# Eight cores, a convolution, attention and a mixture of experts: the widening of the probabilities on VectorE, a bias matmul of 128 rows, one more image by the moments operation, a new order

## The chip, the cores and the metric

The program runs on the 8 cores of one Trainium2 chip, each core with its own engines: TensorE (PE), VectorE (DVE), ScalarE (ACT), GpSimd (POOL) and SyncE (SP), which issues the DMAs. The metric is the device time of the slowest core in microseconds; a run's time is one number, and a kernel is given as the median of several runs. A profile shows one execution, core by core; where nothing else is said, the rows here are of core 4, the slowest in it.

## The reference, cut to what matters

The input x is (32, 128, 28, 28). After the convolutions each image is 784 tokens of 128 channels.

```python
out = conv3x3(binarize(x), binarize(w1))
out = clip(batchnorm_train(out, gamma1, beta1), -1, 1)   # statistics over all 32 images
out = conv3x3(binarize(out), binarize(w2)) + x
x = clip(batchnorm_train(out, gamma2, beta2), -1, 1)     # again over all 32 images
t = tokens(x)                                            # (32, 784, 128)
u = layernorm(t)                                         # attention on u
h = tanh((u @ Wt)[:, :, None] + (u @ Wx)[:, None] + bh)
e = h @ Wa + ba;  only j in [i - 16, i + 16) kept
t = t + softmax(e) @ u
v = layernorm(t)                                         # mixture of 8 experts, two per token
p = softmax(v @ router_w.T);  top 2, weights normalised -> combine (N, 8)
moe = v
for e in range(8):
    moe = moe + combine[:, e:e+1] * (gelu(v @ w1[e] + b1[e]) @ w2[e] + b2[e])
t = t + moe
```

## The kernel before

Each core holds a copy of the whole program. It runs both convolutions for all 32 images, its own four first, since the batch norms need statistics over all of them; the rest it does for its own four images alone. These are cut into two batches b (halves of 392 tokens) of four images j; such a half of an image is a chain, n = 4b + j, so there are eight chains, each with eight experts.

**The convolution.** Images run in 16 pairs g; the nine taps of a pair's two images are matmuls. For the second batch norm every image's sum and sum of squares is needed. Of pair 0's and the last pair's images four half-image moments come from VectorE's moments operation (`half_moments`, L990); the other images' squares are summed by ScalarE (`residual_squares`, L759) and their sums by VectorE as a by-product of the residual additions (`low_residual` L1092, `high_residual` L1084). VectorE brings these into the form of moments (L1028 to L1041, the last of which waits for ScalarE's squares) and aggregates them (L1046); GpSimd takes the root (L675), and `bnneg` (L1122) closes the batch norm.

**The front.** Per batch and image: batch norm (ScalarE L842 or VectorE L1150), clip (VectorE L1155), turning of the windows into token rows on TensorE (L1401), squares on ScalarE (`square_windows`, L849), sums and variances on VectorE (`window_sum` L1158, `window_var` L1161), the reciprocal root on GpSimd (`window_rstd`, L709), `normalise` on VectorE (L1164). Then queries and keys (L1414, L1423), scaled by VectorE (`scale_queries` L1172, `scale_keys` L1180) and put where the additions read them (ScalarE `put_queries`, L858). The 8 additions of queries and keys of a batch (`add`, L532) run on VectorE, but for numbers 2 and 5, which GpSimd runs; each feeds a tanh of 128 x 1568 on ScalarE (L862) and eight `score` matmuls (L1446), and a ring of buffers lets an addition start only when an older score matmul has read its buffer. The softmax over the band follows on VectorE and ScalarE in parts: batch 0 in four parts of one image, batch 1 in one part (band L1193, band_max L1199, subtract_max L1202, exp L872, sum L1205, inverse L1208, divide L1211).

**The widening.** `widen` (L721) spreads a chain's probabilities, 32 columns in the frame of the band, over 128 columns, so that a transpose and a matmul can use them: a product of two tiles of 112 x 512 values in SBUF, into one of two buffers `wide`. It stands on GpSimd. TensorE's `turn_probs` (L1468) waits for it and frees the buffer of two chains ago.

**The experts.** Per chain: probabilities times values (L1480), `add_values` (L1215), layer norm over turned tokens (`turn_t1` L1492 to L1495, t1 statistics L1222 to L1232, rstd on GpSimd L730), the router (logits L1510, top two, weights: L1245 to L1279), `turn_weights` (L1518). ScalarE copies the combine weights twice (`keep_weights`): as fp32 `cT` (L910) and as fp16 `cTh` of 24 rows (L913). SP writes `cT` to DRAM and reads it back broadcast to 128 partitions (`spread_weights`). Per expert: `up` (three fp16 matmuls, L1533 to L1535), gelu (L930), `weigh` (VectorE multiplies by the broadcast weights, L1289), `down` (one fp32 matmul, L1558, or three fp16 ones, L1552 to L1555, for 18 of the 64). All eight `down` of a chain sum in one bank, and ahead of the first one the bias enters it by a matmul of its own (L1544) of `b2hl` and `cTh`: 24 rows, eight biases in three fp16 pieces. `finish` (L1301) adds the chain's result.

**The order.** No scheduler runs on the chip. The table ORDER lists all 718 steps as "name b j"; each engine walks through the table and emits its own steps, so each engine's program is that order cut to it, and the engines wait for each other by semaphores. GpSimd's program is short: rstds, its additions, `low_w1` and `low_w2` (the low parts of the fp16 weights, L703 and L706), the widenings.

## Time and profile before

| | before |
|---|---|
| median of 3 runs | 288.49 us (287.87 to 288.78) |
| the profiled execution's own time | 287.23 us |
| its span, slowest core (4) | 285.5 us, so 1.7 us lie around it |
| spans of the eight cores | 282.2 to 285.5 us |
| TensorE busy on core 4 | 258.2 us (90%) |
| VectorE | 243.8 us (85%) |
| ScalarE | 209.6 us (73%) |
| GpSimd | 58.4 us (20%) |

In a timeline each line gives the start in us, the duration, the engine, the source line, the operation, output and inputs by name and shape, the number of like instructions in a row, and in brackets how long the engine had been idle before and what ended that. Starts of neighbours on one engine can lie up to 0.1 us ahead of the end of the one before. psA, psW, psX and psF are PSUM banks, "arena" is the large SBUF buffer from which most tiles are cut.

### The profile page before, as it was taken

How to read it: one execution, taken by the hardware profiler on the slowest of the kernel's cores; microseconds unless marked ns; L12 is line 12 of the kernel's file. 1: busy time of each engine (PE TensorE's matmuls, PEld its weight loads, DVE VectorE, ACT ScalarE, POOL GpSimd, SP SyncE). 2: the span in 40 equal slices, each digit the busy share in tenths (PEclk: the TensorE clock that was granted, in tenths of full speed). 3: DMA queues.
4: the chain of work that ended last, by engine and by line, in shares of the span. 5: the costliest groups of instructions: out<-in, count | busy, mean ns of one | idle time of the engine just before them, and what ended most of it. 6: DMA issues, size and time to landing. Idle time of an engine off the chain costs nothing.

```text
span 285.5 us, 5090 instructions; the slowest of 8 cores (282.2 to 285.5 us)
## 1 busy us (share of the span) xinstructions
PE 258.2 (90%) x1681; PEld 149.9 (53%) x1681; DVE 243.8 (85%) x609; ACT 209.6 (73%) x388; POOL 58.4 (20%) x75
## 2 busy tenths in 40 slices
PE   5799999997999999987669596979999999999995
PEld 2455555564555555545433251645665666665552
DVE  1489999998799999876999899887989889898785
ACT  1349999892579999998699589975647775776752
POOL 8300000005000000001575586311061210200000
PEclk9999999999999999999999999997999999999999
DMA  6999999200000000000000000071506346073470
GB/s 160 295 323 319 330 325 311 63 2 0 0 0 5 0 2 0 0 2 2 0 3 0 2 0 0 5 171 55 227 5 252 84 175 239 19 254 107 153 282 28
DMA packets 12202, 30.00 MB, mean 105 GB/s; under 512 B 2216, under 2 KB 6032, under 8 KB 12176
## 3 DMA queue, kind: packets, MB, share of 16 engines
...
## 4 chain that ended last, share of the span: by engine, by line
PE 60%; DVE 15%; ACT 10%; DMA 7%; issue 6%; POOL 2%; SPq 0%; DVEq 0%; ACTq 0%; POOLq 0%
PE psX L1558 12%; PE psA L1347 8%; PE psW L1347 6%; PE psF L1347 6%; PE psX L1347 6%; DMA arena<-in_x_dram 4%; DVE arena L532 4%; ACT arena L862 4%; DMA arena<-token_weights 2%; ACT arena L759 2%; PE psA L1533 2%; PE psX L1533 2%; PE psX L1535 2%; PE psX L1534 2%; PE psA L1534 2%
## 5 line engine op out<-in xcount | busy, mean ns | idle before, releaser
L759 ACT ACTIVATE arena<-arena 128x784 bf16<-128x784 f32 (+1 forms) x52 | 44.0, 847 | 0.4
L1289 DVE TENSOR_TENSOR arena<-arena 128x392 f32<-128x392 f32 x64 | 35.5, 586 | 5.2 <-PE psX L1558 2.7
L1558 PE MATMUL psX<-arena,w2f 128*128 128x392 f32 x92 | 39.2, 525 | 0.8 <-DVE arena L1289 0.7
L755 ACT ACTIVATE arena<-arena 128x784 f16<-128x784 f32 (+1 forms) x34 | 27.5, 810 | 0.4
L1347 PE MATMUL psW<-arena 128*128 128x392 f16 x144 | 25.8, 333 | 1.8 <-DVE arena L972 1.8
L1347 PE MATMUL psA<-arena 128*128 128x392 f16 x144 | 25.8, 332 | 1.6 <-DVE arena L972 1.6
L1347 PE MATMUL psX<-arena 128*128 128x392 f16 x144 | 25.8, 332 | 0.1
L1347 PE MATMUL psF<-arena 128*128 128x392 f16 x144 | 25.8, 332 | 0.0
L862 ACT ACTIVATE arena<-arena,bh 128x1568 f32<-128x1568 f32 x16 | 24.6, 1593 | 1.4 <-DVE arena L532 1.4
L675 POOL TENSOR_TENSOR bnv<-bnv,neg_half 128x1 f32<-128x1 f32 x2 | 1.2, 576 | 115.1 <-DVE bnv L1047 115.1
L930 ACT ACTIVATE arena<-psA,rwT 128x392 f32<-128x392 f32 x32 | 18.6, 580 | 4.0 <-PE psA L1535 3.7
L930 ACT ACTIVATE arena<-psX,rwT 128x392 f32<-128x392 f32 x32 | 18.6, 581 | 3.7 <-PE psX L1535 3.5
L730 POOL TENSOR_TENSOR arena<-arena,neg_half 98x4 f32<-98x4 f32 x8 | 9.5, 1194 | 55.8 <-DVE arena L1227 55.7
L1347 PEld LDWEIGHTS psW<-arena 128*128 128x128 f16 x144 | 13.9, 97 | 12.4 <-DVE arena L972 2.2
L1347 PEld LDWEIGHTS psA<-arena 128*128 128x128 f16 x144 | 13.9, 97 | 12.5 <-issue 1.8
L1558 PEld LDWEIGHTS psX<-arena,w2f 128*128 128x128 f32 x92 | 16.2, 196 | 7.1 <-issue 2.6
L1347 PEld LDWEIGHTS psX<-arena 128*128 128x128 f16 x144 | 13.9, 97 | 10.8 <-DVE arena L972 0.5
L1347 PEld LDWEIGHTS psF<-arena 128*128 128x128 f16 x144 | 14.0, 97 | 10.4
L1446 PE MATMUL psF<-arena,wa 128*32 128x392 f32 x128 | 13.4, 503 | 6.4 <-ACT arena L862 6.3
L972 DVE TENSOR_TENSOR arena<-arena 128x784 f16<-128x784 f16 x31 | 17.7, 572 | 0.6
L1084 DVE SCALAR_TENSOR_TENSOR arena<-arena 128x784 f32<-128x784 f32 x16 | 15.5, 970 | 1.0 <-ACT arena L749 1.0
L749 ACT ACTIVATE arena<-psA 128x784 f32<-128x784 f32 x8 | 6.6, 824 | 12.5 <-PE psA L1347 12.0
...
## 6 DMA issues: line engine op xcount, KB each, us to landing
...
```

The source lines that it names most:

```text
L532: return e.tensor_tensor(o_, q_, k_, ALU.add)
L755: a_.activation(halves_of(conv1[:, 2 * g + 1, :])[:, h0:h1], halves_of(rounded[:, g % 2, :])[:, h0:h1], ACT.Copy, bias=-ROUND_EVEN, accum_ ...
L759: return a_.activation(squares, v, ACT.Square, accum_out=sums[:, 1, n:n + 1])
L862: a_.activation(v, v, ACT.Tanh, bias=bh4[:, 0:1]).then_inc(s_tanh, 1)
L930: a_.activation(hidden[:, v % HIDDEN_RING, :], up[v % 2][:, 0:HALF], ACT.Gelu, bias=rwT[:, 1, j:j + 1], scale=1.0 / W_SCALE).then_inc(s_ge ...
L972: v_.tensor_tensor(img(pads[:, n % PAD_RING, :])[:, 1:1 + SIDE, 1:1 + SIDE], rows_of(bits[:, g % 2, 0:T]), rows_of(bits[:, g % 2, T:]), AL ...
L1084: v_.scalar_tensor_tensor(xres[:, n, :], rounded[:, g % 2, :], ROUND_EVEN, xres[:, n, :], ALU.subtract, ALU.add, accum_out=sums[:, 0, at:a ...
L1289: v_.tensor_tensor(weighed[:, v % WEIGHED_RING, :], hidden[:, v % HIDDEN_RING, :], spread[:, b % SPREAD_RING, j * HALF:(j + 1) * HALF], AL ...
L1347: ins = mm(dst[:, b, 0:HALF], cw[:, c, k * P:(k + 1) * P], pad[:, b * ROWS + k // 3:b * ROWS + k // 3 + ROWS, k % 3:k % 3 + SIDE], start=( ...
L1446: ins = mm(psF[COLS * c:COLS * (c + 1), 0, 0:HALF], w_, h[:, (BLOCKS * b + j) % RING, at_:at_ + HALF], start=(j == 0), stop=(j == BLOCKS - 1))
L1533: mm(dst, w1hl[:, 0, j, :], high, start=True, stop=False)
L1558: mm(acc[:, 0:HALF], w2f[:, j, :], weighed[:, v % WEIGHED_RING, :], start=False, stop=(j == EXPERTS - 1)).then_inc(s_down, 1)
```

## The change

Four things. `widen` moves from GpSimd to VectorE, with the same operands and the same waits. The bias matmul gets 128 rows in place of 24: `b2hl` and `cTh` are 128 rows tall, GpSimd fills both with zeros (`b2hl` among the constants, `cTh` among the fills behind the second batch norm's root), and ScalarE writes the upper 24 rows of `cTh` as before, the first time behind a wait for the fills. Of pair 13's first image the squares no longer come from ScalarE: VectorE takes its moments in two halves in the loop at pair 14. And ORDER is another permutation of the same 718 steps; its text is cut here to its first lines.

```diff
@@ -104,91 +104,91 @@
 ORDER = """
-    scale_w1 0 0, window_rstd 0 0, window_rstd 0 1, turn_windows 0 0, batch_norm 0 0, scale_w2 0 0, clip 0 0,
-    window_rstd 0 2, clip 0 1, batch_norm 0 1, batch_norm 0 2, batch_norm 0 3, clip 0 2, clip 0 3, turn_windows
...
+    low_w1 0 0, turn_windows 0 0, turn_windows 0 1, batch_norm 0 0, scale_w2 0 0, scale_w1 0 0, turn_windows 0
+    2, batch_norm 0 1, window_rstd 0 0, clip 0 0, window_rstd 0 1, clip 0 1, window_rstd 0 2, batch_norm 0 2,
...
 """
@@ -211,7 +211,7 @@
 CONST_LOADS = 20
-POOL_WA, POOL_PADS, POOL_IDENT, POOL_ALL = 1, 2, 6, 21
+POOL_WA, POOL_PADS, POOL_IDENT, POOL_ALL = 1, 2, 6, 22
 def build(nc, x, w1, w2, gamma1, beta1, gamma2, beta2, Wt, Wx, bh, Wa, ba, router_w,
@@ -271,7 +271,7 @@
         b2f = sb("b2f", [STACK, P])
         b2hi = sb("b2hi", [STACK, P], F16)
         b2low = sb("b2low", [STACK, P])
-        b2hl = sb("b2hl", [STACK, P], F16)
+        b2hl = sb("b2hl", [P, P], F16)
         b2rows = sb("b2rows", [STACK, 2])
         w1hl = sb("w1hl", [P, 2, EXPERTS, P], F16)
         w2f = sb("w2f", [P, EXPERTS, P])
@@ -279,8 +279,8 @@
         bnp = sb("bnp", [P, 4])
         bna = sb("bna", [P, 2, 2])
         bnv = sb("bnv", [P, 2, 5])
-        halves1, halves2 = 2 * (PAIRS - len(LOW_SUMMED)), 4
-        summed1, summed2 = PAIRS + len(LOW_SUMMED), IMAGES - 2
+        halves1, halves2 = 2 * (PAIRS - len(LOW_SUMMED)), 6
+        summed1, summed2 = PAIRS + len(LOW_SUMMED), IMAGES - 3
         stats = sb("stats", [P, halves1 * 6 + IMAGES * 3])
         moments = stats[:, halves1 * 6:].rearrange("p (m s) -> p m s", s=3)
         sums = sb("sums", [P, 2, IMAGES])
@@ -338,7 +338,7 @@
         rstd2, at = shared(arena, at, [TOK, 2, LT])
         xhl, at = shared(arena, at, [P, 2, 2 * HALF], F16)
         cT, at = shared(arena, at, [EXPERTS, 2, HALF])
-        cTh, at = shared(arena, at, [STACK, 2, HALF], F16)
+        cTh, at = shared(arena, at, [P, 2, HALF], F16)
         tw, at = shared(arena, at, [TOK, LT, STACK])
         tw_high, at = shared(arena, at, [TOK, LT * EXPERTS], F16)
         logits, at = shared(arena, at, [TOK, LT, EXPERTS])
@@ -472,7 +472,7 @@
         def sums_2(g, high):
-            return g if high else LAST + g
+            return g if high else LAST + g - (g == LAST - 1)
         def split_at(v):
@@ -651,6 +651,7 @@
                          allow_small_or_imprecise_dtypes=True))
+            link(g_.memset(b2hl[:, :], 0.0))
             link(g_.memset(b2rows[:, :], 1.0))
             link(g_.affine_select(out=b2rows[:, 0:1], in_=b2rows[:, 0:1], compare_op=ALU.is_gt, fill=0.0,
                                   base=2 * EXPERTS, pattern=[[0, 1]], channel_multiplier=-1))
@@ -681,13 +682,13 @@
             link(g_.tensor_tensor(b2low[:, :], b2f[:, :], b2hi[:, :], ALU.subtract))
             link(g_.tensor_tensor(b2f[:, :], b2hi[:, :], b2rows[:, 0:1].to_broadcast([STACK, P]), ALU.mult))
             link(g_.tensor_tensor(b2low[:, :], b2low[:, :], b2rows[:, 1:2].to_broadcast([STACK, P]), ALU.mult))
-            g_.tensor_tensor(b2hl[:, :], b2low[:, :], b2f[:, :], ALU.add).then_inc(s_fwok, 1)
+            g_.tensor_tensor(b2hl[0:STACK, :], b2low[:, :], b2f[:, :], ALU.add).then_inc(s_fwok, 1)
             g_.tensor_tensor(edges[:, :, :], edges[:, :, :], ba_t[:, 0:1].unsqueeze(2).to_broadcast([TILE, NT, BAND]),
                              ALU.add).then_inc(s_fwok, 1)
             bn_rstd(1)
             for v in (tokens[:, :, 0:EDGE], tokens[:, :, EDGE + T:], q4[:, 0:QPAD], q4[:, QPAD + HALF:],
-                      k4[:, 0:KPAD], k4[:, KPAD + HALF:], sc[:, 0:EDGE], sc[:, EDGE + HALF:]):
+                      k4[:, 0:KPAD], k4[:, KPAD + HALF:], sc[:, 0:EDGE], sc[:, EDGE + HALF:], cTh[:, :, :]):
                 ins = g_.memset(v, 0.0)
             ins.then_inc(s_stats, 1)
@@ -713,16 +714,6 @@
                     pool.wait_ge(s_k, b + 1)
                     pool.wait_ge(s_q4, b + 1)
                     qk_sum(g_, b, j).then_inc(s_add[1], 1)
-                if name == "widen":
-                    pool.wait_ge(s_prob, part_of(b, j))
-                    if n > 1:
-                        pool.wait_ge(s_wT, n - 1)
-                    reps = WIN // BAND
-                    g_.tensor_tensor(
-                        wide[:, n % 2, :].rearrange("p (i a r) -> p i a r", a=reps, r=BAND),
-                        prob_of(b)[:, j * HT:(j + 1) * HT, :].unsqueeze(2).to_broadcast([TILE, HT, reps, BAND]),
-                        band01[:, :].rearrange("p (a r) -> p a r", a=reps).unsqueeze(1)
-                        .to_broadcast([TILE, HT, reps, BAND]), ALU.mult).then_inc(s_wide, 1)
                 if name == "t1_rstd":
                     pool.wait_ge(s_var2, n + 1)
                     if n > 1:
@@ -822,7 +813,6 @@
                 round_high(1, LAST, side, side + 1)
                 keep_high(1, LAST, side, side + 1)
             residual_squares(LAST - 1, 1)
-            residual_squares(LAST - 2, 0)
             residual_squares(LAST - 1, 0)
             residual_squares(LAST, 1)
@@ -910,7 +900,9 @@
                     a_.activation(cT[:, n % 2, :], first_bank(n)[0:EXPERTS, 0:HALF], ACT.Copy).then_inc(s_cT, 1)
                     if n > 1:
                         act.wait_ge(s_down, EXPERTS * (n - 2) + 1)
-                    a_.activation(cTh[:, n % 2, :], first_bank(n)[0:STACK, 0:HALF], ACT.Copy).then_inc(s_cTh, 1)
+                    if n == 0:
+                        act.wait_ge(s_stats, 1)
+                    a_.activation(cTh[0:STACK, n % 2, :], first_bank(n)[0:STACK, 0:HALF], ACT.Copy).then_inc(s_cTh, 1)
                 if name == "high_w2":
                     act.wait_ge(s_w2ok, 1)
@@ -1090,7 +1082,7 @@
                 at = sums_2(g, 0)
                 r = halves_of(xres[:, 2 * g, :])[:, h0:h1]
                 v_.scalar_tensor_tensor(r, conv_ps[g % SLOTS_A][:, h0:h1, 0:HALF], 1.0, r, ALU.mult, ALU.add,
-                                        accum_out=sums[:, 0, at:at + 1] if 0 < g < LAST else None).then_inc(s_resid[0], h1 - h0)
+                                        accum_out=sums[:, 0, at:at + 1] if g not in (0, LAST - 2, LAST) else None).then_inc(s_resid[0], h1 - h0)
             for g in range(2):
                 bits_of_conv1(g)
@@ -1110,6 +1102,9 @@
                     entry[0] = halves1 - halves2
                     for side in range(2):
                         half_moments(s_resid[0], 2, xres[:, 0, :], side)
+                if g == LAST - 1:
+                    for side in range(2):
+                        half_moments(s_resid[0], 2 * LAST - 2, xres[:, 2 * (LAST - 2), :], side)
             for side in range(2):
                 low_residual(LAST, side, side + 1)
             half_moments(s_resid[0], 2 * LAST + 1, xres[:, 2 * LAST, :], 0)
@@ -1210,6 +1205,16 @@
                     after("inverse", count)
                     v_.tensor_tensor(prob_, prob_, pinv[:, rows_].unsqueeze(2).to_broadcast(full), ALU.mult).then_inc(s_prob, 1)
+                if name == "widen":
+                    dve.wait_ge(s_prob, part_of(b, j))
+                    if n > 1:
+                        dve.wait_ge(s_wT, n - 1)
+                    reps = WIN // BAND
+                    v_.tensor_tensor(
+                        wide[:, n % 2, :].rearrange("p (i a r) -> p i a r", a=reps, r=BAND),
+                        prob_of(b)[:, j * HT:(j + 1) * HT, :].unsqueeze(2).to_broadcast([TILE, HT, reps, BAND]),
+                        band01[:, :].rearrange("p (a r) -> p a r", a=reps).unsqueeze(1)
+                        .to_broadcast([TILE, HT, reps, BAND]), ALU.mult).then_inc(s_wide, 1)
                 if name == "add_values":
                     dve.wait_ge(s_pv, n + 1)
                     v_.tensor_tensor(half_of(j, b), second[:, 0:HALF],
```

On ScalarE, behind the close of the second batch norm, the front began so (L842 batch norms, L836 `high_w1`, L849 squares, L855 and L858 the first queries):

```order
L842 ACTIVATE arena<-arena,bnv 128x416 x2
L836 ACTIVATE w1hl<-w1f 128x1024
L849 ACTIVATE arena<-psA 128x512 x2
L849 ACTIVATE arena<-psW 128x512 x2
L842 ACTIVATE arena<-arena,bnv 128x368 x4
L855 ACTIVATE arena<-psX 128x408
L858 ACTIVATE psF<-arena 128x472
```

And after the change (the lines are L832, L826, L839, L909 `high_w2`, L845):

```order
L832 ACTIVATE arena<-arena,bnv 128x416
L826 ACTIVATE w1hl<-w1f 128x1024
L832 ACTIVATE arena<-arena,bnv 128x416
L832 ACTIVATE arena<-arena,bnv 128x368
L839 ACTIVATE arena<-psA 128x512
L832 ACTIVATE arena<-arena,bnv 128x368
L839 ACTIVATE arena<-psA 128x512
L839 ACTIVATE arena<-psW 128x512
L832 ACTIVATE arena<-arena,bnv 128x368 x2
L839 ACTIVATE arena<-psW 128x512
L839 ACTIVATE arena<-psA 128x512
L839 ACTIVATE arena<-psX 128x512
```

The third and fourth batch norm now stand ahead of the first square, and the other squares among the batch norms.

On VectorE, the second batch's additions (L532, x2 for two in a row) stood so; L1211 is `divide` 0 0, L1172 and L1180 scale queries and keys, L1215 is `add_values` 0 0:

```order
L1211 TENSOR_TENSOR arena<-arena 112x128
L1172 TENSOR_TENSOR arena<-psX,arena 128x392
L1180 TENSOR_TENSOR arena<-psF,arena 128x408
L1205 TENSOR_REDUCE arena<-arena 112x4
L532 TENSOR_TENSOR arena<-psX,arena 128x4x448 x2
L1193 TENSOR_TENSOR arena<-psF,edges 112x128
L1215 TENSOR_TENSOR arena<-psA,arena 128x392
L1199 TENSOR_REDUCE arena<-arena 112x4
L532 TENSOR_TENSOR arena<-psX,arena 128x4x416 x2
L1208 RECIPROCAL arena<-arena 112x4
```

And after the change (L1167 and L1175 scale queries and keys, L1206 is `divide`, L1213 `widen`, L1220 `add_values`):

```order
L1167 TENSOR_TENSOR arena<-psX,arena 128x392
L1206 TENSOR_TENSOR arena<-arena 112x128
L1175 TENSOR_TENSOR arena<-psF,arena 128x408
L1213 TENSOR_TENSOR arena<-arena,band 112x512
L532 TENSOR_TENSOR arena<-psX,arena 128x4x448 x2
L1206 TENSOR_TENSOR arena<-arena 112x128
L532 TENSOR_TENSOR arena<-psX,arena 128x4x416
L1213 TENSOR_TENSOR arena<-arena,band 112x512
L1220 TENSOR_TENSOR arena<-psA,arena 128x392
L1200 TENSOR_REDUCE arena<-arena 112x4
L532 TENSOR_TENSOR arena<-psX,arena 128x4x416
```

`widen` 0 0 came in ahead of the first of these additions, `divide` 0 1 between the second and the third, and `widen` 0 1 between the third and the fourth.

On TensorE, around the first chain's bias and first `down` (L1492 and L1493 are the end of `turn_t1` 0 2, L1544 the bias, L1558 `down`, L1518 `turn_weights` 0 1), before:

```order
L1492 MATMUL psW<-centre,arena 98x128
L1493 MATMUL psW<-centre,arena 98x128
L1544 MATMUL psX<-arena,b2hl 128x392
L1558 MATMUL psX<-arena,w2f 128x392 x3
L1518 MATMUL psW<-ident,arena 24x98 x4
L1558 MATMUL psX<-arena,w2f 128x392
L1533 MATMUL psA<-arena,w1hl 128x392
```

And after the change (L1538 to L1540 `up` 0 6, L1549 the bias, L1563 `down`, L1497 and L1498 the start of `turn_t1` 0 2):

```order
L1538 MATMUL psA<-arena,w1hl 128x392
L1539 MATMUL psA<-arena,w1hl 128x392
L1540 MATMUL psA<-arena,w1hl 128x392
L1549 MATMUL psX<-arena,b2hl 128x392
L1563 MATMUL psX<-arena,w2f 128x392 x2
L1497 MATMUL psW<-centre,arena 98x128
L1498 MATMUL psW<-centre,arena 98x128
```

`turn_t1` 0 2, and further down `up` 0 7 too, moved from ahead of the first `down` to behind it.

## Rows read from the trace of the kernel before

**Rows 1.** Table of windows: us; then PE, PEld, DVE, ACT, POOL busy; clock, DMA.

```profile
192.00:210.00 18.00, 17.06 (x91) 10.19 (x91) 14.88 (x48) 10.51 (x22) 2.93 (x3) 0.91 0.32 119
210.00:225.00 15.00, 14.99 (x100) 9.47 (x99) 12.56 (x38) 9.72 (x21) 5.97 (x5) 1.00 0.34 124
```

**Rows 2.** Timeline of VectorE, close of the second batch norm.

```profile
123.86 0.97 DVE L1092 SCALAR_TENSOR_TENSOR arena<-psF,arena 128x784 f32<-128x784 f32 x1 [1.51 <-PE psF L1356]
...
126.68 0.56 DVE L990 BATCH_NORM_STATS2 stats<-arena 128x6 f32<-128x392 f32 x1
...
129.29 0.20 DVE L1041 TENSOR_TENSOR stats<-sums,stats 128x30 f32<-128x30 f32 x1 [1.39 <-ACT arena L759]
...
131.52 0.15 DVE L1122 TENSOR_SCALAR bnv<-bnv 128x1 f32<-128x1 f32 x1
```

**Rows 3.** Timeline of ScalarE, the last sums of squares.

```profile
126.22 0.86 ACT L759 ACTIVATE arena<-arena 128x784 bf16<-128x784 f32 x1
...
127.27 0.86 ACT L759 ACTIVATE arena<-arena 128x784 bf16<-128x784 f32 x1
```

**Rows 4.** Timeline of VectorE, from the first addition to the first `weigh`.

```profile
143.09 7.28 DVE L532 TENSOR_TENSOR arena<-psF,arena 128x1664 f32<-128x1664 f32 x4 [0.22 <-ACT psF L858]
150.29 0.68 DVE L1158 TENSOR_REDUCE arena<-arena 128x4 f32<-128x512 f32 x1
...
163.73 3.96 DVE L532 TENSOR_TENSOR arena<-psX,arena 128x1792 f32<-128x1792 f32 x2
...
176.03 1.88 DVE L532 TENSOR_TENSOR arena<-psX,arena 128x1664 f32<-128x1664 f32 x1
...
192.19 1.52 DVE L1289 TENSOR_TENSOR arena<-arena 128x392 f32<-128x392 f32 x3 [0.89 <-DMA arena<-token_weights]
```

**Rows 5.** Timeline of ScalarE in the same stretch.

```profile
154.76 3.08 ACT L862 ACTIVATE arena<-arena,bh 128x1568 f32<-128x1568 f32 x2
...
180.16 1.28 ACT L930 ACT_TABLE_LOAD   x1
...
182.92 0.47 ACT L910 ACTIVATE arena<-psW 8x392 f32<-8x392 f32 x1
```

**Rows 6.** Timeline of TensorE, the first `turn_probs`.

```profile
163.93 0.60 PE L1468 MATMUL psW<-ident,arena 112*128 112x112 f32 x4 [2.38 <-POOL arena L721]
```

**Rows 7.** Timeline of TensorE around one chain's bias.

```profile
217.43 0.23 PE L1492 MATMUL psW<-centre,arena 128*98 128x128 f16 x1
...
217.89 0.33 PE L1533 MATMUL psA<-arena,w1hl 128*128 128x392 f16 x1
...
218.22 0.33 PE L1535 MATMUL psA<-arena,w1hl 128*128 128x392 f16 x1
218.48 0.33 PE L1544 MATMUL psX<-arena,b2hl 24*128 24x392 f16 x1
218.75 0.93 PE L1558 MATMUL psX<-arena,w2f 128*128 128x392 f32 x2
219.51 0.33 PE L1533 MATMUL psX<-arena,w1hl 128*128 128x392 f16 x1
...
221.52 0.85 PE L1558 MATMUL psX<-arena,w2f 128*128 128x392 f32 x2
222.20 0.33 PE L1533 MATMUL psX<-arena,w1hl 128*128 128x392 f16 x1
```

**Rows 8.** Instructions of line L1211: count, ns min/median/max, first and last start, forms.

```profile
L1211 DVE TENSOR_TENSOR arena<-arena x5: 259/284/672, 162.2 to 203.3; 112x128 f32<-112x128 f32 x4, 112x512 f32<-112x512 f32 x1
```

**Rows 9.** Timeline of GpSimd: its last addition, two widenings.

```profile
170.44 3.05 POOL L532 TENSOR_TENSOR arena<-arena 128x1664 f32<-128x1664 f32 x1 [0.69 <-PE psF L1446]
...
209.55 2.61 POOL L721 TENSOR_TENSOR arena<-arena,band 112x512 f32<-112x512 f32 x2
```

**Rows 10.** Timeline of VectorE beside those widenings.

```profile
208.15 0.56 DVE L1289 TENSOR_TENSOR arena<-arena 128x392 f32<-128x392 f32 x1
...
211.22 1.37 DVE L1289 TENSOR_TENSOR arena<-arena 128x392 f32<-128x392 f32 x1 [0.83 <-PE psX L1558]
```

166 lines of the change are left out of this document (83 added, 83 removed).

## The prediction

> **What bounds the kernel now.** I read the table of windows first, then the timelines of single engines backwards from the end, all on core 4, the slowest. From 192 us on TensorE is busy 17.06 of 18 and 14.99 of 15 us [rows 1], and so it goes on to 270: each matmul starts when the one before lets it, and the end moves with the sum of TensorE's work behind the first `weigh`. The first `weigh` starts at 192.19, released by the transfer of the broadcast weights [rows 4]. That transfer hangs on a chain in which VectorE and ScalarE take turns: the close of the second batch norm (131.52, [rows 2]), the first addition of queries and keys (143.09), the second batch's additions (163.73 to 176.03), the router, `keep_weights` (182.92, [rows 5]) and the DMA. So there are three pieces: up to `bnneg` at 131.52; from there to the first `weigh`, 60.67 us; from there to the end, where TensorE sets the pace and VectorE is second with 14.88 of 18 and 12.56 of 15 us [rows 1], which leaves it 3.12 + 2.44 = 5.6 us in those 33.
>
> **The close of the batch norm: -1.0 us.** VectorE waits 1.39 us at 129.29 for ScalarE's sums of squares [rows 2]. ScalarE runs them 127.27 - 126.22 = 1.05 us apart [rows 3]. One of them goes, so the wait ends about 1.0 us earlier and 0.35 us of it remains: VectorE's own part isn't late. In its place VectorE runs two `half_moments` of 0.56 us [rows 2], ahead of the 1.51 us that it idles at 123.86, waiting for TensorE [rows 2]: 1.12 us fits and costs nothing. Without that cover they would cost 1.12 behind 123.86, of which the 1.39 hides all but what the gain needs: -0.3 in all. I take -1.0, with -1.1 and -0.3 as ends.
>
> **From `bnneg` to the first `weigh`: +3.3 us.**
> (a) Ahead of the first addition VectorE now has `window_sum` 1 0 and 1 1 as well; before, they stood between additions. One is 0.68 by its row [rows 4], some 0.6 from start to start since neighbours overlap: two 1.2. ScalarE does four batch norms and `high_w1` ahead of its first square, in place of two and `high_w1`, and VectorE's `window_sum` 0 0 waits for that ahead of `clip` 0 3: some 0.3. Together +1.5.
> (b) Between the first batch's additions those sums are gone (-1.2), but `window_sum` 1 2 and two small `window_var` come in (0.6 + 0.2): -0.4. The first batch's tanh ends about 1.1 later than the 157.84 of [rows 5].
> (c) `widen` 0 0 stands ahead of the second batch's first addition. Its price on VectorE isn't in this trace. The nearest row is `divide` of a batch-1 block, 112 x 512 values with one operand broadcast: 672 ns [rows 8]. I take 0.67; the ends are 0.56, VectorE's `weigh` of 128 x 392 [rows 10], and 1.31, GpSimd's own `widen` (2.61 for two, [rows 9]). So +0.7.
> (d) Between 163.73 and 176.03 [rows 4] VectorE gets `widen` 0 1 (0.6) and `low_x2` 0 0 (0.5), loses some 0.25 of band work, and `t1_normalise` 0 0 waits for GpSimd's rstd, 0.75 us by my walk of the order: +1.6.
> (e) Behind tanh 1 7, ScalarE had a table load of 1.28 us and a `gelu` ahead of `keep_weights` [rows 5]. Now `keep_weights` 0 0 stands ahead of all `gelu`, and `low_x2` 0 0 is done by then: -1.1.
> (f) `widen` 0 1 meets GpSimd's addition 1 5. While GpSimd widens at 209.55 [rows 9], a `weigh` at 211.22 takes 1.37 us, where the one at 208.15 takes 0.56 [rows 10]: two instructions that each read two tiles of SBUF shut each other out. GpSimd's addition 1 5 reads two such tiles for 3.05 us and waits for TensorE's `score` 1 0 (170.44, [rows 9]). Counted from `scale_keys` 1 0, my walk has it run from 5.65 to 8.7, and `widen` 0 1 come up at 6.7, so that it would stand until 8.7: 2.0. That the widening comes up second hangs on 1.05 us of my walk, and the ends are 0 and 2.4. I take half of 2.0: +1.0.
> Sum: 1.5 - 0.4 + 0.7 + 1.6 - 1.1 + 1.0 = +3.3, with 1.2 (the waits in (a), (d) and (f) vanish) and 4.6 as ends. TensorE waited 2.38 us for GpSimd's `widen` at 163.93 [rows 6], but the additions didn't hang on that. GpSimd's `low_w1` moves ahead of the rstds, and its additions no longer queue behind `widen` 0 0 and `low_w2`: nothing on this chain, as VectorE does the rest of the additions in any case.
> The Trainium skill, SBUF — State Buffer, section Who interferes with whom, says that a VectorE instruction with two SBUF inputs contends with a GpSimd one that reads SBUF, and that whoever issues first holds the ports for its whole instruction. The 1.37 agrees. By that rule (f) is the full 2.0 and the time a rival's, below.
>
> **The bias matmul: -2.0 us.** The matmuls of an `up` follow each other (218.22 - 217.89) / 2 = 0.165 apart [rows 7]. The bias comes not at 218.385 but at 218.48, 0.095 late; the next starts 0.27 behind it, 0.105 more than 0.165; and that pair of fp32 matmuls takes 219.51 - 218.75 = 0.76 where the pair at 221.52 takes 0.68 [rows 7], another 0.08. Together 0.28 per chain. With 128 rows I expect the bias to run as its neighbours do. Seven of the eight stand where TensorE bounds (the first waits for the first `weigh` anyway): 7 x 0.28 = 2.0. No row shows the 128-row form; the ends are 0, if the gaps come from the wait on `cTh` or anything else, and 2.3 with the eighth. The added memset runs on GpSimd ahead of a TensorE step that still waits for `clip` 0 0, which covers it; without that cover its own fraction of a microsecond would show.
>
> **Order on TensorE: +0.95 us.** `up` 0 7 (3 x 0.165 = 0.50) and `turn_t1` 0 2 (217.89 - 217.43 = 0.46, [rows 7]) stood ahead of the first `down`, in time that waited for the weights; now they stand behind it, in the stretch that is full. Ends 0 and 0.95.
>
> **VectorE behind the first `weigh`: +0.6 us.** The widenings of 0 3 and 1 0 to 1 3 fall here (5 x 0.67 = 3.3), with the router steps of 0 1, `low_t1` 0 2 and the softmax's end of 0 3, which moved (1.4, an estimate): 4.7. It gets back what GpSimd's reads cost: 1.37 - 0.56 = 0.81 at 211.22 [rows 10], and as much at a second such meeting: 1.6. Net 3.1 against 5.6 of idle time [rows 1]. That isn't all where it is wanted: my walk has `turn_t1` 0 3 wait 1.25 us for VectorE, of which half is lost. Ends 0 and 2.5 (the net but for 0.5 of slack).
>
> **Sum.** -1.0 + 3.3 - 2.0 + 0.95 + 0.6 = +1.85 us. The profiled execution took 287.23 us (span 285.5 and 1.7 around it) and would come to 289.1. It stands 1.26 under the median of the runs, 288.49; on the median the sum gives **290.3 us**. About 0.3% (0.87 us) is what a measurement of this kernel can tell from no change.
>
> **Rivals.** *The sums arrive and the front is hardly later (faster).* If the front is late only by its lower end, 1.2, and TensorE takes `up` 0 7 and `turn_t1` 0 2 in pauses that it has anyway, -1.0 + 1.2 - 2.0 = -1.8: 286.7; with the upper ends of both gains 286.3. For it: the pauses are there (192 to 210 lacks 0.94 us of busy). Against: four separate steps ahead of the first `weigh` point later. It decides when the first `weigh` stays within 61.9 us of `bnneg`.
> *Gains and later front cancel (same).* No clash of (f), nothing lost behind: -1.0 + 2.3 - 2.0 + 0.3 = -0.4: 288.1.
> *The clash in full (slower).* (f) at 2.0 and no part of the lost time recovered: 290.3 + 1.0 = 291.3.
> *VectorE becomes the bound in the first three chains (slower).* At 1.31 a widening it gets 3.2 us more; the 5.6 are used up and TensorE loses 2.5: 290.3 + 1.9 = 292.2. A longer pause of TensorE ahead of `turn_probs` 0 0 can add to it: in 192 to 210 the granted clock was 0.91 after pauses [rows 1], some 1.6 us.
> *The 128 rows change nothing (slower).* 290.3 + 2.0 = 292.3.
>
> **How the numbers follow.** The forecast, 289.2 to 291.0, has 0.32; the first rival 0.27; cancelling 0.15; the clash in full 0.12; VectorE the bound 0.07; no gain from 128 rows 0.07. Faster is the first rival and a fifteenth of cancelling, 0.28; the same the rest of that and a fifth of the forecast, 0.20; slower the remainder, 0.52. The range goes from the first rival's 286.5 to 292.3, the last one's.
>
> **What would show each step.** The wait at VectorE's spreads step is 0.3 to 0.4 us, and none appears at pair 14. The first `weigh` starts 62 to 65 us behind `bnneg`. `widen` 0 1 reads over 2 us, the others 0.55 to 0.75. The bias starts 0.165 behind its forerunner, and the next 0.165 behind it. VectorE's busy share in the 33 us after the first `weigh` rises to about 0.9, and `weigh` rows of 1.37 us are gone. The forecast falls if the stretch from the first `weigh` to the end is over 1.5 us shorter, or at all longer, or if the first `weigh` keeps its 60.7 us.

## The result and the profile after

The changed kernel took 290.08 us (median of 8 runs), the kernel before 287.48 us beside it (8 runs; the 288.49 ahead of the prediction is the median of the first three). The ratio is 1.0083, 95% interval 1.0059 to 1.0108: slower by some 2.4 us, with an uncertainty of 0.7 us on either side. Forecast were +1.85 us. Ratios compare fast executions alone (the one of 316.54 us, in which one die's granted clock was 0.86, is left out); the profile of e7 below is of a slow one, so its distances are those of cores 0 to 3. The profiled execution took 289.26 us, its slowest core, 3, spans 287.5; the others lie between 284.5 and 286.5.

The three pieces of the prediction, measured core by core. "First addition" and "first `weigh`" count from `bnneg`; the stretch runs from the first `weigh` to VectorE's last instruction. Where a core's granted clock falls to its lower level on the way, the first `weigh` comes later: before, 59.7 on the two cores without a fall, 60.5 to 61.0 on the three with one, 61.9 on the two with two. So the least of the eight cores and their median both stand here:

| | before | after | difference |
|---|---|---|---|
| wait at the spreads step | 1.39 | 0.36 | -1.03 |
| `bnneg` to first addition | 11.56 | 13.54 | +1.98 |
| `bnneg` to first `weigh`, least (median) of 8 cores | 59.7 (60.6) | 62.5 (62.9) | +2.8 (+2.3) |
| first `weigh` to the end, least (median) | 89.4 (89.5) | 90.1 (90.3) | +0.7 (+0.8) |

-1.03 + 2.8 + 0.7 = +2.5, which is what the runs show. In the kernel before, core 4, from which the rows of the prediction are, is the only core whose first `weigh` waits for the transfer (0.89 us, [rows 4]). On the other seven VectorE comes to it from its own steps without such a wait (core 0):

```profile
190.29 0.17 DVE L1276 CAST arena<-arena 98x32 f16<-98x32 f32 x1
190.38 1.51 DVE L1289 TENSOR_TENSOR arena<-arena 128x392 f32<-128x392 f32 x3
```

So there VectorE's own work behind `keep_weights` counts too, which the prediction left out of this chain. In the changed kernel four cores wait for the transfer (0.38 to 0.72 us) and four do not.

The closing of the batch norm, in the timeline of VectorE on core 3 (columns as in [rows 2]):

```profile
122.63 1.03 DVE L982 BATCH_NORM_STATS2 stats<-arena 128x6 f32<-128x392 f32 x2
124.23 0.97 DVE L1084 SCALAR_TENSOR_TENSOR arena<-psF,arena 128x784 f32<-128x784 f32 x1 [0.57 <-PE psF L1361]
...
128.63 0.20 DVE L1033 TENSOR_TENSOR stats<-sums,stats 128x29 f32<-128x29 f32 x1 [0.36 <-ACT arena L750]
...
130.90 0.15 DVE L1117 TENSOR_SCALAR bnv<-bnv 128x1 f32<-128x1 f32 x1
```

The two `half_moments` (L982, at 122.63) stand ahead of a wait of 0.57 us for TensorE, where [rows 2] had 1.51; the wait for ScalarE's squares at the spreads step is 0.36. Then the front, on the same engine (answers to [rows 4]):

```profile
130.97 0.83 DVE L1145 TENSOR_SCALAR arena<-arena,bnv 128x416 f32<-128x416 f32 x1
131.84 0.66 DVE L1150 TENSOR_SCALAR arena<-arena 128x416 f32<-128x416 f32 x2
132.41 0.49 DVE L1145 TENSOR_SCALAR arena<-arena,bnv 128x416 f32<-128x416 f32 x1
132.94 2.28 DVE L1150 TENSOR_SCALAR arena<-arena 128x416 f32<-128x416 f32 x1
135.14 0.68 DVE L1153 TENSOR_REDUCE arena<-arena 128x4 f32<-128x512 f32 x1
...
144.45 3.68 DVE L532 TENSOR_TENSOR arena<-psF,arena 128x1664 f32<-128x1664 f32 x2
...
164.50 0.68 DVE L1213 TENSOR_TENSOR arena<-arena,band 112x512 f32<-112x512 f32 x1
165.10 3.95 DVE L532 TENSOR_TENSOR arena<-psX,arena 128x1792 f32<-128x1792 f32 x2
...
170.97 0.69 DVE L1213 TENSOR_TENSOR arena<-arena,band 112x512 f32<-112x512 f32 x1
...
172.23 1.89 DVE L532 TENSOR_TENSOR arena<-psX,arena 128x1664 f32<-128x1664 f32 x1
...
179.09 1.88 DVE L532 TENSOR_TENSOR arena<-psX,arena 128x1664 f32<-128x1664 f32 x1
...
194.04 0.57 DVE L1294 TENSOR_TENSOR arena<-arena 128x392 f32<-128x392 f32 x1 [0.72 <-DMA arena<-token_weights]
```

Two things here were not in the prediction. The first batch norm takes 0.83 us, the next one of the same shape 0.49. And a `clip` (L1150) of 128 x 416 takes 2.28 us at 132.94, where two of them together take 0.66 at 131.84. Both widenings (L1213) read 0.68 and 0.69: `widen` 0 1, at 170.97, meets nothing. GpSimd in the same stretch (answers to [rows 9]):

```profile
130.38 1.19 POOL L692 MEMSET arena<- 128x32 f32 x9
132.86 2.13 POOL L704 TENSOR_TENSOR w1hl<-w1f,w1hl 128x1024 f16<-128x1024 f32 x1 [1.29 <-ACT w1hl L826]
...
164.72 3.37 POOL L532 TENSOR_TENSOR arena<-arena 128x1664 f32<-128x1664 f32 x1 [5.67 <-DVE arena L1175]
171.72 3.06 POOL L532 TENSOR_TENSOR arena<-arena 128x1664 f32<-128x1664 f32 x1 [3.63 <-PE psF L1451]
```

The fills (L692) last until 131.57 and the batch norm until 131.80; `low_w1` (L704) runs from 132.86 to 134.99, and the `clip` from 132.94 to 135.22. And of the clash that was forecast the other half came: `widen` 0 0 was there first, and GpSimd's addition 1 2 took 3.37 us in place of 3.06; addition 1 5 started at 171.72, three quarters of a microsecond behind `widen` 0 1. ScalarE's `keep_weights` (answer to [rows 5]):

```profile
184.81 0.49 ACT L900 ACTIVATE arena<-psW 8x392 f32<-8x392 f32 x1
```

That is 53.9 us behind `bnneg`, where it was 51.4 (182.92 - 131.52). Behind the first `weigh`, the table of windows on core 3 (answer to [rows 1]) and TensorE on core 0, whose clock stood at its upper level throughout that stretch (answers to [rows 6, 7]):

```profile
192.00:210.00 18.00, 15.73 (x105) 10.39 (x104) 16.30 (x65) 12.21 (x26) 1.02 (x1) 1.00 0.45 151
210.00:225.00 15.00, 14.81 (x92) 9.27 (x91) 12.82 (x43) 9.49 (x22) 2.61 (x2) 1.00 0.37 122
```

```profile
204.56 0.33 PE L1540 MATMUL psX<-arena,w1hl 128*128 128x392 f16 x1
206.24 0.23 PE L1497 MATMUL psW<-centre,arena 128*98 128x128 f16 x1 [1.35 <-DVE arena L1224]
...
206.64 0.22 PE L1498 MATMUL psW<-centre,arena 128*98 128x128 f16 x1
206.69 0.33 PE L1549 MATMUL psX<-arena,b2hl 128*128 128x392 f16 x1
206.86 0.84 PE L1563 MATMUL psX<-arena,w2f 128*128 128x392 f32 x2
207.53 0.50 PE L1523 MATMUL psW<-ident,arena 98*24 98x98 f32 x4
```

VectorE now is busy 16.30 of the first 18 us (14.88 before), TensorE 15.73 (17.06). The bias at 206.69 follows 0.05 behind the transpose matmul, the next matmul 0.17 behind the bias, and the pair takes 207.53 - 206.86 = 0.67: no gap is left of the 0.28. But TensorE stands 1.35 us at `turn_t1` 0 3, waiting for VectorE's `low_t1`; in the kernel before it waited 0.22 there (core 0):

```profile
201.44 0.23 PE L1492 MATMUL psW<-centre,arena 128*98 128x128 f16 x1 [0.22 <-issue]
```

### The profile page after: what moved, and what is told of

It reads as the page before. It is cut to its first block, busy times and chain, and to the rows that moved or that the text cites. A ratio compares the mean times of both kernels' runs of the same rounds, so it can differ in the third digit from the quotient of the medians.

```text
span 287.5 us, 5090 instructions; the slowest of 8 cores (284.5 to 287.5 us)
## 1 busy us (share of the span) xinstructions
PE 256.6 (89%) x1681; PEld 150.3 (52%) x1681; DVE 249.8 (87%) x618; ACT 209.5 (73%) x386; POOL 49.3 (17%) x69
## 4 chain that ended last, share of the span: by engine, by line
PE 57%; DVE 18%; ACT 10%; DMA 7%; issue 5%; POOL 1%; SPq 0%; DVEq 0%; ACTq 0%; POOLq 0%
PE psX L1563 11%; PE psA L1352 8%; PE psW L1352 6%; PE psF L1352 6%; PE psX L1352 6%; ACT arena L852 5%; DMA arena<-in_x_dram 4%; DVE arena L532 4%; DMA arena<-token_weights 2%; PE psA L1485 2%; ACT arena L750 2%; PE psX L1538 2%; PE psX L1540 1%; PE psX L1539 1%; PE psA L1538 1%
## 5 line engine op out<-in xcount | busy, mean ns | idle before, releaser
L750 ACT ACTIVATE arena<-arena 128x784 bf16<-128x784 f32 (+1 forms) x51 | 43.3, 849 | 0.3
L1563 PE MATMUL psX<-arena,w2f 128*128 128x392 f32 x92 | 37.0, 498 | 0.9 <-DVE arena L1294 0.9
L1294 DVE TENSOR_TENSOR arena<-arena 128x392 f32<-128x392 f32 x64 | 34.3, 560 | 2.6 <-ACT arena L922 1.4
L1563 PEld LDWEIGHTS psX<-arena,w2f 128*128 128x128 f32 x92 | 16.0, 190 | 5.3 <-issue 1.3
```

Of the source, the lines that this page charges most:

```text
L750: return a_.activation(squares, v, ACT.Square, accum_out=sums[:, 1, n:n + 1])
L1294: v_.tensor_tensor(weighed[:, v % WEIGHED_RING, :], hidden[:, v % HIDDEN_RING, :], spread[:, b % SPREAD_RING, j * HALF:(j + 1) * HALF], AL ...
L1563: mm(acc[:, 0:HALF], w2f[:, j, :], weighed[:, v % WEIGHED_RING, :], start=False, stop=(j == EXPERTS - 1)).then_inc(s_down, 1)
```

## The experiments

All ratios are to the kernel before, run beside on the same chip, with 95% intervals. The distances of all of them, counted as above:

| run | ratio | first addition | first `weigh`, least (median) | stretch, median |
|---|---|---|---|---|
| before | 1 | 11.56 | 59.7 (60.6) | 89.5 |
| after | 1.0083 | 13.54 | 62.5 (62.9) | 90.3 |
| e1 bias alone | 0.9963 (0.9949 to 0.9978) | 11.90 | 60.0 (60.1) | 87.5 |
| e2 moments alone | 0.9992 (0.9975 to 1.0010) | 11.57 | 59.7 (61.3) | 89.5 |
| e3 both of them | 0.9924 (0.9909 to 0.9939) | 11.90 | 60.7 (61.7) | 87.5 |
| e4 all three, old order | 1.0097 (1.0074 to 1.0120) | 11.91 | 63.1 (63.9) | 89.5 |
| e5 after, `low_w1` behind addition 0 2 | 1.0292 (1.0263 to 1.0321) | 12.74 | 66.8 (68.1) | 90.3 |
| e6 after, widening on GpSimd | 1.0143 (1.0125 to 1.0162) | 13.54 | 62.7 (63.9) | 91.7 |
| e7 e3 with batch 0's widening on VectorE | 1.0060 (1.0039 to 1.0080) | 11.90 | 63.2 (64.4) | 87.5 |
| e8 e3 with batch 1's widening on VectorE | 1.0008 (0.9992 to 1.0023) | 11.93 | 60.1 (62.2) | 89.7 |
| e9 after, `low_w1` behind `window_rstd` 0 3 | 1.0055 (1.0025 to 1.0085) | 12.74 | 61.7 (62.9) | 90.1 |
| e10 e3 with the fill of `cTh` moved | 0.9912 (0.9883 to 0.9940) | 11.56 | 59.7 (60.7) | 87.5 |
| e11 e3, GpSimd reads nothing for batch 1 | 0.9920 (0.9893 to 0.9947) | 11.91 | 60.0 (60.8) | 87.2 |
| e12 after, `turn_t1` 0 3 moved | 1.0095 (1.0062 to 1.0129) | 13.54 | 62.3 (63.3) | 90.6 |

In e3 no core comes to the first `weigh` undisturbed: on the one of 60.7 without a fall of the clock it waits 0.59 us for the transfer. e1 and e11, with the same first addition, read 60.0 where nothing disturbs, so 60.0 is taken for e3 as well.

### e1, e2, e3: the two gains, one by one

```diff
 e1, in the kernel before (with POOL_ALL 22, the memset of b2hl and the wait for s_stats, as in the change):
-        b2hl = sb("b2hl", [STACK, P], F16)
+        b2hl = sb("b2hl", [P, P], F16)
-        cTh, at = shared(arena, at, [STACK, 2, HALF], F16)
+        cTh, at = shared(arena, at, [P, 2, HALF], F16)
-                      ..., sc[:, EDGE + HALF:]):
+                      ..., sc[:, EDGE + HALF:], cTh[:, :, :]):
 e2, in the kernel before (with halves2, summed2, sums_2 and accum_out as in the change):
-            residual_squares(LAST - 2, 0)
+                if g == LAST - 1:
+                    for side in range(2):
+                        half_moments(s_resid[0], 2 * LAST - 2, xres[:, 2 * (LAST - 2), :], side)
 e3: both
```

> The kernel before with one edit: the bias matmul has 128 rows (b2hl and cTh 128 rows tall, zeroed by GpSimd). Theory (gaps beside the 24-row matmul): the bias starts 0.165 us behind its forerunner and the next matmul 0.165 behind it, in all eight chains, 0.28 us won in each of the seven that TensorE bounds: -2.0 us, ratio 0.993. The longer fill of cTh may hold VectorE's first batch norm up by some 0.3 us (its row read 0.83 us in place of 0.49 in the changed kernel), so -1.7 is the other end. Rival (the gaps come from waits): the gaps stay, 0 us.

> The kernel before with one edit: pair 13's first image by VectorE's moments in place of ScalarE's squares. Theory: the wait at the spreads step falls from 1.39 to 0.35 us and bnneg comes 1.0 us earlier, all of it reaches the end: -1.0 us, ratio 0.9965. Rival (VectorE's own part becomes late, or the front takes it back): -0.3 to 0 us.

> The kernel before with both edits, bias of 128 rows and the moments image; widening on GpSimd and the old order as they were. Theory (the two are independent, one ahead of the front and one behind it): the sum, -3.0 us (-2.7 with the longer fill), ratio 0.990. Rival (one hides the other): no more than -2.0.

TensorE around one chain's bias in e1 (core 0):

```profile
203.15 0.33 PE L1538 MATMUL psX<-arena,w1hl 128*128 128x392 f16 x1
203.32 0.33 PE L1547 MATMUL psX<-arena,b2hl 128*128 128x392 f16 x1
203.48 0.82 PE L1561 MATMUL psX<-arena,w2f 128*128 128x392 f32 x2
204.14 0.33 PE L1536 MATMUL psA<-arena,w1hl 128*128 128x392 f16 x1
```

0.17, 0.16 and 0.66 us: all three gaps of [rows 7] are gone, and the stretch falls from 89.5 to 87.5, the 2.0 that were forecast. The fill of `cTh` takes 0.34 of it back at the first addition (11.90), so 1.7 us should be left; the median span of a core over the compared runs falls by just that, from 283.9 to 282.2, the time of the slowest core by 1.1. e2 brings `bnneg` forward as forecast (its median over the cores from 131.2 to 130.2), but the time of the kernel by nothing that can be told from no change: in its profiled execution four of eight cores take 61.9 to 62.4 us to the first `weigh`, where the least take 59.7, and the slowest core sets the time. The median span falls by 1.1 us (283.9 to 282.8). Together (e3) they give -2.2 us in time and -2.6 in the median span (281.3), so beside the bias the moments image is worth what was forecast. In the spans both terms stand; the bias loses a third of a microsecond to its own fill.

### e4, e7, e8: what the widening costs on VectorE

```diff
 e4: the changed kernel, ORDER of before but for
-    widen where GpSimd had them
+    widen 0 j behind divide 0 j; 1 0 behind divide 1 0; 1 1 behind logit_sum 0 3; 1 2, 1 3 behind add_values 1 0, 1 1
 e7: e3, with batch 0's four on VectorE in those places, batch 1's on GpSimd
 e8: e3, with batch 1's four on VectorE in those places, batch 0's on GpSimd
```

> All three edits of the change, in the old order: of ORDER only the widenings are moved, as far as they must be on VectorE (each of batch 0 right behind its divide; 1 0 behind divide 1 0, 1 1 behind logit_sum 0 3, 1 2 and 1 3 behind add_values 1 0 and 1 1). Theory (the new order makes the loss, of 2.8 us ahead of the first weigh and 1.4 at one wait behind it): the two gains stay, the widenings 0 0 and 0 1 lengthen the chain to the first weigh by 0.6 each and the contention's 1.6 us is won back off the path: -3.0 + 1.2 = -1.8 us, ratio 0.994. Rival (the widening on VectorE makes the loss): VectorE is late in the first three chains whatever the order, 0 to +2.4 us.

> The kernel before with the two edits (bias of 128 rows, moments image), and of the widenings only batch 0's four on VectorE, each right behind its divide; batch 1's stay on GpSimd. Theory (each VectorE widening ahead of the first weigh lengthens the chain by its own 0.68 us): the first weigh comes 4 x 0.68 = 2.7 us later than with the two edits alone, the stretch behind it is the same 87.5 us, ratio to before 0.9924 + 0.0095 = 1.002. Rival (only the two among the additions lie on the chain): +1.3 us, ratio 0.997.

> The kernel before with the two edits, and of the widenings only batch 1's four on VectorE (1 0 behind divide 1 0, 1 1 behind logit_sum 0 3, 1 2 and 1 3 behind add_values 1 0 and 1 1); batch 0's stay on GpSimd. Theory (VectorE, not TensorE, sets the pace in the first chains, so that what it gets there it loses): the first weigh as with the two edits alone, the stretch behind it 2.0 us longer than 87.5, ratio to before 0.9924 + 0.007 = 0.999. Rival (VectorE has 5.6 us to spare there and wins back 1.6 us of contention): the stretch unchanged, ratio 0.992.

In e4 the rival won: with all three edits in the old order the kernel is as slow as with the new order, 1.0097 beside 1.0083. That is +2.8 us, a little above the rival's 0 to +2.4. From e3 to e4 only the widening moves, and the ratio goes up by 0.0173, 5.0 us, close to the whole of what eight widenings take on VectorE, 8 x 0.68 = 5.4.

e7 and e8 say where. Batch 0's four make the first `weigh` 3.1 us later on undisturbed cores (63.2 against 60.0) and leave the stretch at 87.5. Not all of that is the widenings themselves. With `widen` 0 0 gone from GpSimd, `low_w2`, which stood behind it, runs earlier and beside two `subtract_max` (e7, core 0):

```profile
158.27 2.15 POOL L707 TENSOR_TENSOR w2hl<-w2f,w2hl 128x1024 f16<-128x1024 f32 x1
```

```profile
159.62 1.14 DVE L1207 TENSOR_TENSOR arena<-arena 112x128 f32<-112x128 f32 x2
```

In e3 and e8, where GpSimd's `widen` 0 0 still stands ahead of `low_w2`, these two take 0.48; e4 reads 1.13 to 1.15 as e7 does. So 0.66 of the 3.1, and of e4's 5.0, is a clash that the move of the widening brought with it, and about 2.45 is left for four widenings of 0.68 (2.7), 1.0 of it behind `keep_weights`, where `widen` 0 2 and 0 3 stand. Batch 1's four make the stretch 2.2 us longer (89.7 against 87.5) and leave the first `weigh` where it was, as the theory said. The ratio of e7 rose by 0.0136 or 3.9 us, more than these distances; the mean granted clock over its compared runs was 0.987, over e3's 0.994, and what lowered it stays open. In e8 TensorE pauses at the transposes that wait for VectorE's `low_t1`, at three chains (core 4):

```profile
201.76 0.23 PE L1509 MATMUL psW<-centre,arena 128*98 128x128 f16 x1 [1.01 <-issue]
...
214.52 0.23 PE L1509 MATMUL psW<-centre,arena 128*98 128x128 f16 x1 [0.29 <-issue]
...
227.00 0.23 PE L1509 MATMUL psW<-centre,arena 128*98 128x128 f16 x1 [0.56 <-issue]
```

Each starts 0.10 us behind the end of `low_t1`, which the third place shows, with the `widen` just ahead of it on VectorE (L1225, L1236):

```profile
225.05 0.68 DVE L1225 TENSOR_TENSOR arena<-arena,band 112x512 f32<-112x512 f32 x1
...
226.34 0.56 DVE L1236 TENSOR_TENSOR arena<-arena 128x392 f16<-128x392 f32 x1
```

Before and in e3, only the first of these places showed a pause, of 0.22 us. The three together grew by 1.6 us, most of the stretch's 2.2.

### e11: what the contention was worth

```diff
 e3, in GpSimd's widen:
+                    if b == 1:
+                        g_.memset(wide[:, n % 2, :], 0.0).then_inc(s_wide, 1)
+                        return
```

> The kernel before with the two edits, widening on GpSimd; batch 1's four widenings are replaced by fills with zeros (so batch 1's attention is left out of the output), which write the same tile but read nothing. Theory (the two weigh rows of 1.4 to 1.6 us are VectorE shut out by GpSimd's reads, and TensorE has no pause there, so the contention costs the end nothing): all weigh rows 0.55 to 0.57, the stretch behind the first weigh the same 87.5 us within 0.3, ratio 0.992. Rival (the prediction's: these 1.6 us of VectorE's time are worth what they take in the first chains): the stretch 0.5 to 1.6 us shorter, ratio 0.988 to 0.990.

All `weigh` of e11 (core 1), and of e3 (core 0), in the list of one line's instructions (ns min/median/max):

```profile
L1297 DVE TENSOR_TENSOR arena<-arena x64: 554/558/568, 189.9 to 274.2; 128x392 f32<-128x392 f32 x64
```

```profile
L1294 DVE TENSOR_TENSOR arena<-arena x64: 555/559/1572, 191.2 to 275.8; 128x392 f32<-128x392 f32 x64
```

The longest `weigh` falls from 1572 to 568 ns, and the stretch from 87.5 to 87.2; the ratio doesn't move (0.9920 against 0.9924). What GpSimd's reads took from VectorE was, but for 0.3 us, time that TensorE didn't wait for. e11 shows this where batch 1's widenings are not on VectorE; e8, where they are and the long `weigh` rows are gone too, bounds the rest: 2.2 of their 2.7 us were lost, so about 0.5 came back, from the end of the contention or from idle time. So the prediction's credit of 1.6 us was worth 0.3 to about 0.5.

### e5, e9, e10: GpSimd's reads and fills in the front

```diff
 e5:  low_w1 0 0 from the head of ORDER to behind add 0 2
 e9:  low_w1 0 0 from the head of ORDER to behind window_rstd 0 3
 e10: e3, and
-                      ..., sc[:, EDGE + HALF:], cTh[:, :, :]):
+                      ..., sc[:, EDGE + HALF:]):
                 if name == "low_w1":
+                    g_.memset(cTh[:, :, :], 0.0).then_inc(s_fill, 1)
```

> The changed kernel with one step moved: GpSimd's low_w1 goes back behind its addition 0 2, as before; every other engine's program is as in the changed kernel. Theory (low_w1 reads two SBUF tiles for 2.13 us and shuts VectorE's clip 0 2 out, 2.28 us in place of 0.33): the clip reads 0.33 again, and the next step, window_sum 0 0, then waits for ScalarE's first square, which is there 3.6 us behind bnneg (it runs at 4.2 now): the first addition comes 0.6 us earlier, and so does the end, ratio to before 1.006. Rival 1 (the clip bears the whole of the first addition's +1.97): 1.6 to 1.9 us earlier, ratio 1.002. Rival 2 (the clip's long row has another cause, the batch norm ahead of it): no change.

> The changed kernel with one step moved: GpSimd's low_w1 behind its window_rstd 0 3, in the 3.4 us that it idles there ahead of its addition 0 2 (and so early enough for TensorE's keep_warm matmuls, which read w1hl and waited 3.7 us when low_w1 stood behind that addition). Theory (low_w1 shut VectorE's clip 0 2 out): the clip reads 0.38 us in place of 2.28, the first addition comes 12.74 us behind bnneg in place of 13.54, the first weigh 0.8 us earlier than the changed kernel's 62.5, ratio to before 1.0083 - 0.0028 = 1.0055. Rival (a later step takes it back, TensorE's windows or keep_warm): the first weigh as in the changed kernel, 1.008.

> The kernel before with the two edits (bias of 128 rows, moments image), and GpSimd's fill of cTh moved out of the fills behind the batch norm's root to just ahead of low_w1, under a semaphore of its own. Theory (the longer fill holds VectorE's first batch norm up, 0.82 us in place of 0.49): the batch norm reads 0.49 again, the first addition comes 11.56 us behind bnneg in place of 11.90, and the end 0.34 us earlier than with the two edits alone: ratio to before 0.9924 - 0.0012 = 0.991. Rival (the front hides it): 0.992 with the first weigh unchanged.

e5 missed by far: 1.0292. TensorE's `keep_warm` matmuls read `w1hl`, whose low half is `low_w1`'s work, and they stood in TensorE's order ahead of the first scores (core 4 of e5):

```profile
147.23 4.86 PE L1319 MATMUL psA<-w1hl,ident 128*128 128x392 f16 x20 [3.68 <-POOL w1hl L704]
152.02 1.19 PE L1451 MATMUL psF<-arena,wa 128*32 128x392 f32 x12
```

```profile
131.40 0.38 DVE L1150 TENSOR_SCALAR arena<-arena 128x416 f32<-128x416 f32 x1
...
146.30 0.97 DVE L1156 TENSOR_SCALAR arena<-arena 128x4 f32<-128x4 f32 x2
```

TensorE waited 3.68 us, twenty `keep_warm` matmuls then took 4.86 us in place of 3.48, and with them the scores, the ring of additions and all of the front came later. What was to be tried is there all the same: the `clip` reads 0.38 and the first addition stands at 12.74 in place of 13.54. And the new place of `low_w1` hit another VectorE step, two `window_var` of 0.97 us in place of 0.23. In e9 `low_w1` runs early enough for `keep_warm` and beside no such step: first addition 12.74 again, first `weigh` 61.7 in place of 62.5, ratio 1.0055, each as the theory put it. The ratios' intervals overlap, and on the median core the gain is lost again to falls of the clock ahead of the first `weigh` (62.9, as in the changed kernel); on every core the first addition comes the 0.8 us earlier. So `low_w1` at the head of the order cost 0.8 us there. e10 does the same for the fill (core 0):

```profile
129.27 0.49 DVE L1157 TENSOR_SCALAR arena<-arena,bnv 128x416 f32<-128x416 f32 x1
129.79 0.74 DVE L1162 TENSOR_SCALAR arena<-arena 128x416 f32<-128x416 f32 x2
```

The first batch norm reads 0.49 again, the first addition stands at 11.56, as before the change. 0.9912 against e3's 0.9924 is the 0.34 us that was expected, though the intervals overlap and the ratios alone can't tell the two apart. e10 has the lowest ratio here, 2.5 us below the kernel before: the change without its widening and its order.

### e6, e12: the new order itself

```diff
 e6:  the changed kernel with the widen branch back in GpSimd's program
 e12: the changed kernel's ORDER with
+    TensorE: down 1 0, down 1 1, turn_t1 0 3
+    VectorE: gap 0 2, add_values 0 3, weigh 1 0, weigh 1 1, low_t1 0 3, chosen 0 2
```

> The changed kernel with the widening back on GpSimd (its steps of GpSimd put in an order in which they can run: widen 0 0 behind window_rstd 1 3, widen 0 2 behind low_w2, the t1_rstd among the widenings); all other engines keep the new order. Theory (VectorE's widenings make the loss, on the path ahead of the first weigh and behind it): the two widenings among the second batch's additions take 1.2 us less, turn_t1 0 3 waits less than its 1.35 us, in all -2 to -3 us, ratio to before 0.999. Rival (the new order itself makes it): within 0.5 us of the changed kernel, ratio 1.008.

> The changed kernel with the order around turn_t1 0 3 alone altered: TensorE runs down 1 0 and down 1 1 ahead of it; VectorE runs add_values 0 3 right behind gap 0 2, then weigh 1 0, weigh 1 1, low_t1 0 3, and only then chosen 0 2, divide 1 0 and the rest. Theory (TensorE's 1.35 us there is the way from weigh_values 0 3 over add_values, high_t1 and low_t1 with too little TensorE work beside it, an affair of the order, and all of it is lost): the pause falls below 0.5 us, the stretch behind the first weigh is 0.9 to 1.0 us shorter than the changed kernel's 90.1, ratio to before 1.0083 - 0.0033 = 1.005. Rival (VectorE is full there, and what it does later is missed later): a pause of about 1 us turns up at a later step of the chain, ratio 1.008.

Both went against their theory. In e6 VectorE is rid of all widenings and the kernel is slower than the changed one (1.0143), with a pause of TensorE of 1.34 us at `turn_t1` 0 3 as in the changed kernel. But e6 has a loss of its own: GpSimd's `t1_rstd` 0 2 stands behind `widen` 0 3, and VectorE's `t1_normalise` (L1237) waits for it (core 0):

```profile
197.55 1.28 POOL L722 TENSOR_TENSOR arena<-arena,band 112x512 f32<-112x512 f32 x1 [10.17 <-DVE arena L1216]
198.78 1.02 POOL L731 TENSOR_TENSOR arena<-arena,neg_half 98x4 f32<-98x4 f32 x1
```

```profile
199.83 0.69 DVE L1237 TENSOR_TENSOR arena<-psW,arena 98x512 f32<-98x512 f32 x1 [1.77 <-POOL arena L731]
```

In the changed kernel that wait is 0.33. The 1.4 us more are as much as the stretch grew from the changed kernel to e6 (90.3 to 91.7). So e6 doesn't price the new order without the widening on VectorE; and as the wait lies ahead of TensorE's pause, it doesn't show what makes the pause either.

In e12 that pause is gone, and 0.20, 0.47 and 0.22 us stand at three later places, each waiting for VectorE (core 2):

```profile
205.51 1.58 PE L1563 MATMUL psX<-arena,w2f 128*128 128x392 f32 x4 [0.20 <-DVE arena L1294]
...
208.00 0.51 PE L1523 MATMUL psW<-ident,arena 98*24 98x98 f32 x4 [0.47 <-DVE arena L1284]
...
212.59 0.56 PE L1506 MATMUL psA<-ident,arena 98*128 98x98 f32 x4 [0.22 <-DVE arena L1237]
```

The stretch is no shorter (90.6): the rival came, with 0.89 us of later pauses for its 1. What VectorE gave to one step it missed at the next. How much of the stretch's +2.8 against e3 (90.3 - 87.5) is the widening and how much `up` 0 7 and `turn_t1` 0 2 behind the first `down`, no run here separates.

## Why the prediction was right, and where it was not

The time, the sign and the size came out: 290.08 for 290.3, +2.4 for +1.85. That the time is so near is in part luck: it was counted from 288.49, 1.0 us above the median of the kernel before beside the changed one. The steps did less well than the sum: the way to the first `weigh` was forecast 0.5 us too long and the stretch behind it 1.2 us too short. By the prediction's own sign the forecast falls, since it asked that this stretch be not "at all longer", and it is 0.7 to 0.8 longer.

- **The close of the batch norm, -1.0.** Held: the wait fell by 1.03 us, and the two moments fitted into TensorE's wait. In the kernel's time it shows only beside the bias (e3); alone (e2) it shows in the median span and not in the slowest core.
- **The bias, -2.0.** Held to the tenth in the stretch (e1), by all three gaps. That its fill costs nothing failed: the prediction looked at TensorE's step behind it, and missed VectorE's batch norm, which the fill held up by 0.34 us. The Trainium skill, TensorEngine Tiling (Array Packing), section Key Properties, says that changing the tiling mode drains TensorE. The 0.28 us per 24-row matmul, gone at 128 rows in e1, would fit that; that 24 rows amount to such a change no run here shows.
- **From `bnneg` to the first `weigh`, +3.3; measured +2.8.** Without (f), the +2.3 of (a) to (e) was short by 0.5, and (f) was wrong: GpSimd's addition 1 5 came 0.75 us behind `widen` 0 1, not 1.05 ahead. `score` 1 0, for which it waits, was later than my walk had it. The clash was looked for at the wrong instruction. It was at `low_w1` and the `clip`, in the sentence that said `low_w1` moves and costs "nothing on this chain": 0.8 us (e9). With the fill's 0.34 taken off too, (a) is 13.54 - 0.8 - 0.34 - 11.56 = 0.84, not 1.5. Two errors of the same kind and opposite sign, a clash forecast that didn't come and one that came unforecast, made the sum look better than it was. On cores without a fall of the clock, counted up to the second batch's first addition, from there to VectorE's last one, and on to `keep_weights`, (b) and (c) together read 0.0 for +0.3, (d) +1.7 for +1.6 and (e) -1.2 for -1.1; the two widenings took 0.68 and 0.69.
- **TensorE's order and VectorE behind the first `weigh`, +0.95 and +0.6.** Too small together: with the bias's -2.0 the stretch should have been 0.45 shorter, and is 0.7 to 0.8 longer, so these two made +2.7 to +2.8. The failed step is the one on VectorE: it set 1.6 us of contention won back against the widenings, and those were worth 0.3 (e11) to about 0.5 (e8); and it took VectorE's 5.6 us of idle time as room for the rest. It foresaw the pause at `turn_t1` 0 3, 1.25 us for 1.35, but not that without it others come (e12).
- **The rivals.** None came in full. The one that was nearest is "VectorE becomes the bound", and it decided at its forecast price of 0.67 per widening, not at the 1.31 that the prediction asked for. 5.6 us of idle time in 33 were no reserve: in e8 2.7 us of widenings cost 2.2, at transposes of TensorE that wait for VectorE.

So the whole is this: two gains of about 2.6 us together (e3, median span) are outweighed by the move of the widening. In the old order it costs 5.0 us (e3 to e4, 0.0173), the clash with `low_w2` included. With the new order the move and the order together cost 4.6 (e3 to the changed kernel, 0.0159): the first `weigh` is 0.6 us earlier than in e4 and the stretch 0.8 longer. What the new order would cost by itself stays open.
